# Mixing the expert outputs on three engines, with bn_stats for the moments, in a macaron block (feed-forward, attention, feed-forward)

**Trace summary.** How to read it: one execution, slowest core, us unless ns; L and a number is a source line. 1 busy time by engine, 2 the same in 40 slices (tenths; PEclk the granted TensorE clock), 3 DMA queues, 4 the chain that set the end, 5 groups by cost and what they waited for, 6 DMA issues and landing times. The chain is left out here.

```text
span 1220.3 us, 20752 instructions
## 1 busy us (share of the span) xinstructions
PE 1013.7 (83%) x5784; PEld 804.0 (66%) x5784; DVE 912.7 (75%) x1801; ACT 736.3 (60%) x1382; POOL 717.4 (59%) x624
## 2 busy tenths in 40 slices
PE   0789969999834699999999999987668996999973
PEld 0678869999734555665556556643347886999962
DVE  6548855787491389899999999999855786666657
ACT  1445534656593687788878778877334553555550
POOL 2556503555412498888889797989325651555541
PEclk9999978999876999999999999999878997999997
DMA  5622254443450000000000000000062213444358
GB/s 175 246 80 90 79 179 136 139 145 112 132 185 3 3 3 4 2 4 2 4 2 4 2 4 2 3 1 2 1 238 74 92 70 114 147 141 139 107 166 283
DMA packets 80891, 101.10 MB, mean 83 GB/s; under 512 B 17680, under 2 KB 69136, under 8 KB 80656
## 3 DMA queue, kind: packets, MB, share of 16 engines
q1 hardware_dynamic: 66880, 63.94, 17.7%
q0 software_dynamic: 13056, 35.80, 7.8%
q10 hardware_dynamic: 848, 0.04, 0.0%
HBM read 54.30 MB, written 44.45 MB: 81 GB/s over the span
## 5 line engine op out<-in xcount | busy, mean ns | idle before, releaser
L1796 POOL TENSOR_TENSOR at_feat<-at_feat,at_p 128x1024 f32<-128x1024 f32 x132 | 250.6, 1903 | 50.2 <-DVE at_p L1739 31.5
L1388 PE MATMUL at_psS<-at_feat,at_tri 128*128 128x512 f32 x528 | 250.1, 597 | 10.3 <-DVE at_prod L1658 8.6
L1658 DVE TENSOR_TENSOR at_prod<-at_psS,at_qs 128x1024 f32<-128x1024 f32 x132 | 160.1, 1213 | 13.0 <-PE at_psS L1388 12.5
L1674 DVE TENSOR_REDUCE at_y<-at_prod 128x64 f32<-128x1024 f32 x132 | 159.6, 1209 | 0.2
L1388 PEld LDWEIGHTS at_psS<-at_feat,at_tri 128*128 128x128 f32 x528 | 94.0, 190 | 85.6 <-issue 82.9
L1806 POOL TENSOR_TENSOR at_turns<-at_kvs,theta_turns 128x1024 f32<-128x1024 f32 x66 | 130.4, 1976 | 9.2 <-ACT at_kvs L1545 9.2
L1413 PE MATMUL at_psW<-wchi,at_xh 128*128 128x288 f32 x264 | 98.7, 374 | 35.1 <-ACT at_qs L1507 32.5
L1188 POOL DMA_INDIRECT slots_y<-f1wide,f1index x72 | 69.1, 959 | 97.7 <-DVE f1index L968 45.1
L1188 POOL DMA_INDIRECT slots_y<-f2wide,f2index x72 | 69.7, 968 | 90.9 <-ACT f2wide L758 51.2
L1514 ACT ACTIVATE at_psA<-at_turns 128x512 f32<-128x512 f32 x132 | 78.8, 597 | 38.7 <-DVE at_turns L1666 38.6
L1666 DVE SCALAR_TENSOR_TENSOR at_turns<-at_psA,at_turns 128x512 f32<-128x512 f32 x132 | 89.9, 681 | 12.3 <-ACT at_psA L1514 12.3
(11 more groups left out here) (408 smaller groups left out, 2928.4 us busy)
## 6 DMA issues: line engine op xcount, KB each, us to landing
f1wide<-slots_x SPq DMA_DIRECT2D x72, 129.0 KB, 2.5
f2wide<-slots_x SPq DMA_DIRECT2D x72, 129.0 KB, 2.2
x_all<-in_x SPq DMA_DIRECT2D x8, 512.0 KB, 9.1
expert_raw<-in_w1t SPq DMA_DIRECT2D x8, 512.0 KB, 6.6
expert_raw<-in_w2t SPq DMA_DIRECT2D x8, 512.0 KB, 9.4
f1y_low<-slots_y SPq DMA_DIRECT2D x16, 256.0 KB, 3.5
f1wide<-slots_y SPq DMA_DIRECT2D x16, 256.0 KB, 3.5
f2y_low<-slots_y SPq DMA_DIRECT2D x16, 256.0 KB, 4.7
```

The lines of the kernel that those rows point to most:

```text
L1388: ins = pe.matmul(psS[j % 2][:, i * GN:(i + 1) * GN], tri1[:, :], feat[n % 2][:, j * PCOLS + i * GN:j * PCOLS + (i + 1) * GN], start=True, ...
L1658: v.tensor_tensor(shape(prod[j][:, :]), shape(psS[j % 2][:, :]), q.unsqueeze(2).to_broadcast([P, 2, REP, HM]), ALU.mult).then_inc(prod_don ...
L1674: v.tensor_reduce(y[n % 2][:, j * HM:(j + 1) * HM], prod[j][:, :].rearrange("p (c g m) -> p g c m", c=2, m=M), AX.XY, ALU.add).then_inc(su ...
L1796: g.tensor_tensor(f, f, w, ALU.mult).then_inc(v_ready, 1)
```

**Timings so far.**

- median of 3 runs: 1222.02 us (1217.62 to 1229.24)
- profiled execution, its own time: 1222.02 us
- span of that execution: 1220.3 us
- PE busy: 1013.7 us (83%)
- DVE busy: 912.7 us (75%)
- ACT busy: 736.3 us (60%)
- POOL busy: 717.4 us (59%)
- closing stretch of f1, mixing on DVE: 329.7 to 363.6 us
- closing stretch of f2, mixing on DVE: 1180.4 to 1215.6 us

**Task.**

```python
x = x + 0.5 * ffn(layernorm(x))
x = x + attention(layernorm(x))
x = x + 0.5 * ffn(layernorm(x))
# in ffn:
expert_weight, expert_idx = lax.top_k(probs, 2)
expert_weight = expert_weight / sum(expert_weight, axis=-1)
flat_out = outb[sorted_e, local_pos] * sorted_w[:, None]
moe_out = zeros((t, C)).at[sorted_tok].add(flat_out)
shared_out = einsum('btf,cf->btc', square(relu(einsum('btc,fc->btf', hidden, ws1))), ws2)
return shared_out + moe_out
# layernorm: (x - mean) / sqrt(var + 1e-5)
```

**Modification.** The work of the mixing is spread over three engines. ScalarE scales the better choice's row by its gate, in its slot (`scale`). VectorE adds the second choice's row times its gate to it, also in the slot (`mix`). GpSimd adds the two tiles of a part to x in one operation of 128x512 (`sum_up`), and that frees the slot. ScalarE's statistics are gone; in `f1` VectorE takes the moments with `bn_stats` (`moments`), and the roots are made by `rsqrt_rows`, which the kernel before uses in its setup. The orders of the three engines' work in the stretch change with it.

```diff
-                def statistics(u):
-                    if store:
-                        return
-                    act.wait_ge(c_added, u + 1)
-                    tiles = range(u * PART, (u + 1) * PART)
-                    for i in tiles:
-                        need(act, squares_ready, i - 1)
-                        act.activation(psH[i % 2][:, 0:D], k["x"][:, i * D:(i + 1) * D], ACT.Copy, scale=-1.0 / D,
-                                       accum_out=k["st"][:, i:i + 1]).then_inc(mean_ready, 1)
-                    for i in tiles:
-                        act.wait_ge(mean_ready, i + 1)
-                        act.activation(psH[i % 2][:, 0:D], k["x"][:, i * D:(i + 1) * D], ACT.Square, bias=k["st"][:, i:i + 1],
-                                       accum_out=k["st"][:, TILES + i:TILES + i + 1]).then_inc(squares_ready, 1)
+                def scale(u):
+                    act.wait_ge(y_in[u % YS], 16 * TOP * (u // YS + 1))
+                    if u == 0:
+                        act.wait_ge(gate_ready, 1)
+                    for i in range(PART):
+                        y = y_rows(u)[:, 0, i, :]
+                        act.activation(y, y, ACT.Copy, scale=gate[:, u * PART + i:u * PART + i + 1]).then_inc(c_scaled, 1)
...
                 high(GROUPS + 1)
+                for u in range(FSB):
+                    scale(u)
                 for f in range(FSB):
                     relu(GROUPS - 1, f)
                     if f:
                         high_hidden(GROUPS - 1, f - 1)
-                    statistics(f)
+                    scale(FSB + f)
                 high_hidden(GROUPS - 1, FSB - 1)
-                for u in range(FSB, PARTS_Y):
-                    statistics(u)
+                for u in range(2 * FSB, PARTS_Y):
+                    scale(u)
...
                 def mix(u):
-                    v.wait_ge(y_in[u % YS], 16 * TOP * (u // YS + 1))
-                    v.wait_ge(out_added, 2 * (u * PART // GT + 1))
-                    for j in range(TOP):
-                        for i in range(PART):
-                            t = u * PART + i
-                            xs, at = k["x"][:, t * D:(t + 1) * D], j * TILES + t
-                            if j:
-                                v.wait_ge(c_first, t + 1)
-                            ins = v.scalar_tensor_tensor(xs, y_rows(u)[:, j, i, :], gate[:, at:at + 1], xs, ALU.mult, ALU.add)
-                            if j == 0:
-                                ins.then_inc(c_first, 1)
-                    ins.then_inc(c_added, 1)
+                    for i in range(PART):
+                        v.wait_ge(c_scaled, PART * u + i + 1)
+                        y0, y1 = (y_rows(u)[:, j, i, :] for j in range(TOP))
+                        at = TILES + u * PART + i
+                        v.scalar_tensor_tensor(y0, y1, gate[:, at:at + 1], y0, ALU.mult, ALU.add).then_inc(c_mixed, 1)
+
+                def moments(u):
+                    if store:
+                        return
+                    v.wait_ge(c_added, u + 1)
+                    for i in range(u * PART, (u + 1) * PART):
+                        ins = v.bn_stats(k["st"][:, 6 * i:6 * i + 6], k["x"][:, i * D:(i + 1) * D])
+                    return ins
...
                 mix(2)
                 mix(3)
+                moments(0)
+                moments(1)
                 for f in range(FSB):
                     square(GROUPS - 1, f)
                     mix(FSB + f)
+                    moments(2 + f)
                 for u in range(2 * FSB, PARTS_Y):
                     mix(u)
+                    moments(u - 2)
                     if u == 2 * FSB + 1:
                         add(GROUPS - 1)
+                moments(PARTS_Y - 2)
+                last = moments(PARTS_Y - 1)
                 if not store:
-                    v.wait_ge(squares_ready, TILES)
-                    rsqrt_squares(ch, v, k, root, k["st"][:, 0:TILES], k["st"][:, TILES:2 * TILES])
+                    ch.link(last)
+                    rsqrt_rows(ch, v, k, root)
...
-                for q in range(EARLY, GROUPS):
-                    for f in range(FSB):
-                        rest(q, f)
+                def sum_up(u):
+                    g.wait_ge(c_mixed, PART * (u + 1))
+                    g.wait_ge(out_added, 2 * (u * PART // GT + 1))
+                    xs = k["x"][:, u * PART * D:(u + 1) * PART * D].rearrange("p (n d) -> p n d", n=PART)
+                    g.tensor_tensor(xs, xs, y_rows(u)[:, 0, :, :], ALU.add).then_inc(c_added, 1)
+
+                for f in range(FSB):
+                    rest(EARLY, f)
+                for u in range(FSB):
+                    sum_up(u)
+                for f in range(FSB):
+                    rest(GROUPS - 1, f)
+                    sum_up(FSB + f)
+                for u in range(2 * FSB, PARTS_Y):
+                    sum_up(u)
```

More of the change, by code:

```diff
@@ L379, in ffn @@
         softplus = s("softplus_chain")
-        c_first, c_added, stored = s("c_first"), s("c_added"), s("stored")
-        mean_ready, squares_ready = s("mean_ready"), s("squares_ready")
+        c_scaled, c_mixed, c_added, stored = s("c_scaled"), s("c_mixed"), s("c_added"), s("stored")
         def xn(m, i):
```

**After the run.** New time over old: 1.0077, so slower.

The changed kernel takes 1230.74 us (median of 16 runs, 1227.77 to 1234.65), the kernel before, timed beside it, 1221.76 us. The ratio is 1.0077, with a 95% interval of 1.0058 to 1.0095: 9.4 us slower, within 7.1 and 11.6. Here and in the experiments a difference in us is the ratio times the time of the kernel before; that ratio is not the quotient of the two medians, and the difference of the medians can lie up to 2 us from it. The profiled execution of the changed kernel took 1230.91 us, its span is 1229.2 us, 8.9 us longer than before.

What follows compares the result with a forecast made beforehand. VectorE was taken as busy throughout the closing stretches, then GpSimd and VectorE taking turns at 40 us a phase. The sum was 1222 + 5 (second phase) + 3 (first) = 1230 us, 8 times in 10 between 1217 and 1243.

Steps and rivals of the forecast that it cites:

- the mechanism in the mixing: Closing stretch of each phase: VectorE and GpSimd take turns where both read two SBUF operands; GpSimd's subtraction stretched 1.28 to 1.58 us.
- the mixing terms: Closing stretch of both phases: sixteen parts 35 us plus four subtractions 5 us, 40 us against 34 and 35 us before.
- bn_stats would take turns too: First phase: bn_stats also takes turns with GpSimd, 13 us more, 1243 us; no chance of its own given.
- the two engines hardly disturb each other: Closing stretches: VectorE and GpSimd work side by side almost undisturbed, about 1216 us; no chance of its own given.
- a part costs 1.28 + 0.9 = 2.2 us: Mixing in both phases: GpSimd's 1.28 us addition and 0.9 us more follow in turn; sixteen parts take 35 us.
- 6 us of later sums in f1: End of the first phase's mixing: GpSimd's sums finish 6 us later, at 40 us against 34 us before.
- 5 us in f2: Second phase: ends about 5 us later, partly because slots are freed only after three engines while the DMA is nearly full.
- 5 us of GpSimd's other work: Closing stretch: GpSimd's four remaining subtractions, 5 us on top of 35 us for sixteen parts.
- 1 us of statistics: End of the first phase: the last statistics add 1 us.
- 1 us of longer roots: End of the first phase: the longer root chain adds 1 us.
- a tail of 5 us: First phase: ScalarE's sums and squares trailed VectorE by about 5 us; the change saves this.

**Why the prediction came true, and where its steps did not.**

The forecast was 1230 us, between 1217 and 1243, most likely within 1%: measured were 1230.74 us against 1221.76 us, 0.77% slower. The direction and the size were right, and so was the mechanism in the mixing, that VectorE and GpSimd take turns. But the mixing terms were too large, one cost was missing, and the errors cancelled: that the number came so close is luck.

**The main cause.** Two things make the change lose. First, half of the mixing's additions move to GpSimd and cost there at least what they save. GpSimd's addition of a part (two tiles of tokens) takes 1.26 us, in which VectorE's mixing (two inputs in SBUF) gets on little; 0.76 us of mixing follow; a part costs 2.02 us where VectorE alone needed 1.6 us. With GpSimd's additions left out, the waits and signals kept, the kernel took 1214.76 us, 6.7 us faster than the kernel before, and VectorE, with the same operations, was busy for 27.5 instead of 37.4 us in f1's mixing and for 21.3 instead of 29.8 us in f2's. So taking turns is shown. Second, GpSimd is now the last engine of each phase, and its DRAIN, the instruction that ends its stream, holds the phase open until 7.3 us after its last addition: some 4.1 us at the end of f2 and 1.2 us in f1, 5.3 of the 7.5 us that can be located (below). The Trainium skill, "SBUF — State Buffer", section "SBUF: two separate sides", says that the two engines share a port pair as an exclusive lock for a whole instruction, and that a VectorE operation with two SBUF inputs needs it against a GpSimd operation that reads SBUF. The traces agree: such an operation took 0.47 us or, started under a GpSimd addition, up to 1.52 us.

**The rivals named in the forecast.** That bn_stats would take turns too and the time be 1243 us did not come: bn_stats took 0.40 us at the median and 0.43 us at the most, two of them 0.74 us with or without a GpSimd addition beside them, and they fitted under GpSimd's 1.26 us. What the same section names as needing the pair is a VectorE operation in a 2-port mode or with two SBUF inputs; bn_stats has one SBUF input, and the trace shows no wait of it. That the two engines hardly disturb each other and the time is 1216 us did not come either: mixing operations stretched from 0.47 to up to 1.52 us.

**Mis-sized step: "a part costs 1.28 + 0.9 = 2.2 us", and so 6 us of later sums in f1 and 5 us in f2.** The forecast added up sixteen such parts and 5 us of GpSimd's other work to 40 us. Measured were 1.26 + 0.76 = 2.02 us a part in the steady stretch of f1; counted from VectorE's last split of the tokens, which begins the closing stretch, the last addition of f1 comes after 37.5 us instead of 34.2 us, 3.3 us later and not 6. The terms behind it, 1 us of statistics and 1 us of longer roots against a tail of 5 us, were nearly right: from the last addition to the last root it took 5.8 us instead of 9.4 us, 3.6 us less where 3 had been counted. So by these figures f1 would have come out even without the DRAIN, not 3 us later. In f2 the stretch grew from 35.5 to 37.2 us in the first pair of traces, and over all traces from 35.0 us (three with the old f2) to 37.1 us (three with the new): 2.1 us and not 5. Why f2 lost less than f1 here was not separated; its DMA engines were at 0.88 of their time before and at 0.84 after.

**Missing term: GpSimd's DRAIN.** The forecast treated the end of a phase as a store's landing or a root chain. In the traces each engine's stream ends in a DRAIN, and GpSimd's lasts until 7.3 us after its last operation. The kernel before had GpSimd done 16 us before VectorE and hid it; the change makes GpSimd the last engine that works. In f2 this moved the end from 4.3 to 8.4 us behind the last addition: 4.1 us, the largest single piece of the loss. A memset of 0.1 us, put at the end of GpSimd's work in the kernel before, cost 4.1 us (1225.88 us; ratio 1.0034, interval 1.0014 to 1.0054) and moved the end of its trace from 4.3 to 8.6 us behind the last addition. The changed kernel with its last four parts added by VectorE had its 4.3 us back (1225.60 us). In f1 the moments were ready at 367.1 us and the roots at 372.1 us, 43.2 us after the last split where the kernel before took 43.6 us; but the DRAIN ended at 373.6 us, and attention began 2.7 us after the roots instead of 1.4: the 0.4 us won on the roots turned into 0.9 us lost.

**The sum.** Over the traces the change costs 1.3 us in f1 (46.0 against 44.7 us, three traces each), 2.1 us in f2's mixing and 4.1 us at the end: 7.5 us of the 9.4 us measured, inside the interval of 7.1 to 11.6 us. The forecast had 3 us in f1 and 5 us in f2, 8 in all, with nothing for the DRAIN, which has 5.3 of the 7.5 us.

**What stays open** is the rest, some 2 us. In the first pair of traces 3 us more lay in f2's routing; that stretch took 133.8 us at a clock of 0.90 and 136.8 us at 0.87 with the old code alike, so no single pair of traces can charge it to the change, though both traces of the changed kernel have the longer one. In all, it took 132.7 to 136.8 us in three traces with the old f1 and 133.4 to 137.0 us in five with a new one. The time ahead of f1's closing stretch, which the change hardly touches, scatters as much: 328.1 to 333.8 us, at a clock of 0.95 to 0.93. Attention took 514.1 to 514.3 us in the three traces with the old f1 and 514.4 to 517.5 us in the five with a new one. Whether the new f1 makes a low clock there more likely was not settled.

**What to carry to other kernels.**

Before elementwise work with two SBUF inputs is moved from VectorE to GpSimd, add their times as if they ran one after the other: here 1.26 + 0.76 us a part replaced 1.6 us. bn_stats, with one SBUF input, lay under GpSimd's additions without being slowed; no other operation of one input was tried. See which engine ends a phase: if GpSimd does, its DRAIN is added to the path; giving the last four additions to VectorE took it off the end again here.

**What the runs showed of the hardware that was not expected.**

GpSimd's DRAIN at the end of a phase took 7.4 us behind a memset of one column (0.1 us) and 8.6 us when issued with a 1.26 us addition in flight, and 8.9 us behind a subtraction of 1.57 us in the kernel before, so each time about 7.3 us beyond the last operation; why was not looked into. ScalarE's at the same place took 0.66 to 0.98 us, SyncE's 0.01 to 0.08 us. The Trainium skill, "VectorE: DVE Perf Modes", section "The DRAIN you can't avoid", tells of DRAINs of about 12 ns on all five engines from the program's beginning and end. In this trace the DRAINs of the barrier between the parts of the program and at its end (L163) took 7 to 40 ns, of that size, but GpSimd's at the end of a phase 8.6 us.

Rows of this barrier in the changed kernel, by queue (duration ns min/median/max):

```profile
L163 SPq DRAIN  x3: 7/7/7, 373.9 to 1228.3; - x3
...
L163 POOLq DRAIN  x3: 34/39/40, 374.5 to 1228.9; - x3
```

The routing of f2, with the same code, took 132.7 to 136.9 us in four traces (the kernel before, the same with a memset at its end, and the change in one phase alone), with TensorE's granted clock at 0.90 or 0.87 over it: 4 us, as much as the largest single piece of this change.
